# Edge-term rows fetched by SyncE in layer 0, last visit's rows by SyncE in layers 1 and 2, and the last superblock of a layer in two halves

### What does this kernel compute?

```python
h = h_in @ Wl
a = (h @ asl)[src_f] + (h @ adl)[dst_f] + ea_f @ (Wel @ ael)
a = jnp.where(a > 0, a, 0.2 * a)
m = jax.ops.segment_max(a, dst_f, num_segments=n)
ea = jnp.exp(a - m[dst_f])
denom = jax.ops.segment_sum(ea, dst_f, num_segments=n)
alpha = ea / denom[dst_f]
out = jax.ops.segment_sum(h[src_f] * alpha[:, None], dst_f, num_segments=n) + bl
mu = jnp.mean(out, axis=-1, keepdims=True)
var = jnp.var(out, axis=-1, keepdims=True)
out = (out - mu) * jax.lax.rsqrt(var + 1e-05) * gl + bel
```

### What does the change do?

In layer 0, the 62 rows of edge terms of superblocks 2 to 25 are fetched by SyncE, one DMA per row (`fetch_t`), from numbers that a small load brings (`load_chunks`); the gathers of the first two superblocks' edge terms stay with GpSimd. GpSimd gathers the rows of all 62 visits there. In layers 1 and 2, SyncE fetches the 62nd visit's rows of every superblock but the very last, whose 62nd visit is padding and is not gathered at all; GpSimd gathers 61. The last superblock of each layer is worked in two halves: the chain runs for the first 31 visits, then these visits, then the chain for the other 31 and their visits, so that a layer has 27 chains (`NU`) instead of 26. The functions on TensorE and ScalarE are split in the same way into `chain`, `visits` and `last_pair`. SyncE's waits for the two halves of `rdall` now stand on a semaphore each.

```diff
+NU = NSB + 1
+VT = NV - HG
+GW = -(-G // 8) * 8
...
-                    def load_sources(order, m_sb):
-                        sp.wait_ge(s["spix_loaded"], 16 * order + 1)
+                    def load_chunks(m_sb):
+                        sp.wait_ge(s["spix_loaded"], 16 * (m_sb - 2) + 1)
                         sp.sem_inc(s["sp_paused"], 1)
-                        sp.dma_start(spix[:, :], vsrc[bass.ds(m_sb * G + G - 1, 1), :]).then_inc(s["spix_loaded"], 16)
-
-                    def fetch_rows(g, order):
+                        sp.dma_start(spix, vchunk[0:1, bass.ds(m_sb * G, GW)]).then_inc(s["spix_loaded"], 16)
+
+                    def fetch_t(m_sb, h, stored):
+
+                        for b in range(2):
+                            sp.wait_ge(t_stored[b], 16 * stored[b])
+                            sp.sem_inc(s["sp_paused"], 1)
+                        sp.wait_ge(s["spix_loaded"], 16 * (m_sb - 2) + 17)
+                        sp.sem_inc(s["sp_paused"], 1)
+                        for r0 in range(0, G, 8):
+                            some = fetch[r0 % 16:r0 % 16 + 8]
+                            sp.load(some, rpix[0:1, 0, r0:r0 + 8])
+                            for r in range(r0, min(r0 + 8, G)):
+                                row = sp.snap(some[r - r0], min_val=0, max_val=NCH - 1)
+                                sp.dma_start(traw[r:r + 1, h, :], tnat[bass.ds(row, 1), :]).then_inc(t_gathered[h], 16)
+
+                    def load_sources(order, m_sb, h):
+                        sp.wait_ge(s["rpix_loaded"], 16 * order + 1)
+                        sp.sem_inc(s["sp_paused"], 1)
+                        sp.dma_start(rpix[:, h, :], vsrc[bass.ds(m_sb * G + G - 1, 1), :]).then_inc(s["rpix_loaded"], 16)
+
+                    def fetch_rows(g, order, h):
 
                         sp.wait_ge(s["slots_free"], 2 * g + 2)
                         sp.sem_inc(s["sp_paused"], 1)
-                        sp.wait_ge(s["spix_loaded"], 16 * order + 17)
+                        sp.wait_ge(s["rpix_loaded"], 16 * order + 17)
                         sp.sem_inc(s["sp_paused"], 1)
                         for r0 in range(0, P, 8):
                             some = fetch[r0 % 16:r0 % 16 + 8]
-                            sp.load(some, spix[0:1, r0:r0 + 8])
+                            sp.load(some, rpix[0:1, h, r0:r0 + 8])
                             for k in range(8):
                                 row = sp.snap(some[k], min_val=0, max_val=N - 1)
-                                sp.dma_start(ring[r0 + k:r0 + k + 1, G - 1, 0:ROW], table[bass.ds(row, 1), :])\
-                                    .then_inc(rows_fetched[k % 2], 16)
+                                sp.dma_start(ring[r0 + k:r0 + k + 1, h * G + G - 1, 0:ROW], table[bass.ds(row, 1), :])\
+                                    .then_inc(rows_fetched[h][k % 2], 16)
...
+                    def stored_for(m_sb):
+                        items = (m_sb + 1) * (EPS_ // 2)
+                        return [items + (EXTRA + 2) // 2, items + (EXTRA + 1) // 2]
...
+                    def load_tail(with_t):
+                        sp.dma_start(strow[0:HG, 0, :], struct[VT:NV, :]).then_inc(struct_loaded[0], 16)
+                        for f in range(2):
+                            sp.dma_start(flags[:, 0, f, 0:HG], perv[f:f + 1, VT:NV]).then_inc(struct_loaded[0], 16)
+                        if with_t:
+                            load_tail_ti()
+
+                    def load_tail_ti():
+                        sp.dma_start(tirow[0:HG, 0, :], tirows[VT:NV, :]).then_inc(ti_loaded[0], 16)
...
-                    def superblock(l, pr, h):
+                    def superblock(l, pr, h, fetches=True):
                         m_sb = 2 * pr + h
                         if isinstance(l, int):
                             store_ti(m_sb, h)
-                        sp.wait_ge(s["struct_used"], l * NSB + m_sb + 1)
+                            load_chunks(m_sb + 2)
+                        sp.wait_ge(s["struct_used"], l * NU + m_sb + 1)
                         load_rows(m_sb + 2, h, not isinstance(l, int))
-                        if h == 0:
-                            load_sources(l * NP2 + pr, m_sb + 2)
+                        inner = not isinstance(l, int)
+                        order = (l - 1) * (NSB - 1) + 2 * pr + h + 2
+                        if inner and fetches:
+                            load_sources(order, m_sb + 2, h)
                         for q in range(2):
                             next_rd(l, m_sb + 1, m_sb + 2, q)
-                        if h == 0:
-                            fetch_rows(l * NSB + m_sb + 2, l * NP2 + pr)
-
-                    with sp.Fori(0, NP2 - 1) as pr:
+                        if inner and fetches:
+                            fetch_rows(l * NSB + m_sb + 2, order, h)
+
+                    with sp.Fori(0, EPAIRS) as pr:
                         for h in range(2):
                             superblock(0, pr, h)
-                    for h in range(2):
-                        store_ti(NSB - 2 + h, h)
-                        sp.wait_ge(s["struct_used"], NSB - 2 + h + 1)
-                        load_rows(h, h, False)
-                        if h == 0:
-                            for q in range(2):
-                                next_rd(0, NSB - 1, 0, q)
+                            fetch_t(2 * pr + h + 2, h, stored_for(2 * pr + h + 2))
+                    with sp.Fori(EPAIRS, NP2 - 1) as pr:
+                        for h in range(2):
+                            superblock(0, pr, h)
+                            fetch_t(2 * pr + h + 2, h, T_STORES)
+                    store_ti(NSB - 2, 0)
+                    sp.wait_ge(s["struct_used"], NSB - 1)
+                    load_tail(False)
+                    for q in range(2):
+                        next_rd(0, NSB - 1, 0, q)
+                    store_ti(NSB - 1, 1)
                     for h in range(2):
                         sp.wait_ge(ti_stored[h], 16 * NP2 + 1)
-                    for h in range(2):
-                        load_ti(h, h)
+                    load_tail_ti()
+                    for h in (1, 0):
+                        sp.wait_ge(s["struct_used"], NU - h)
+                        load_rows(h, h, True)
                     with sp.Fori(1, L) as l:
                         store_table(l)
-                        load_sources(l * NP2 - 1, 0)
+                        load_sources((l - 1) * (NSB - 1), 0, 0)
                         sp.wait_ge(s["table_stored"], 16 * NQ * (l + 1))
-                        fetch_rows(l * NSB, l * NP2 - 1)
+                        fetch_rows(l * NSB, (l - 1) * (NSB - 1), 0)
                         for q in range(2):
                             next_rd(l, 0, 1, q)
-                        with sp.Fori(0, NP2 - 1) as pr:
+                        load_sources((l - 1) * (NSB - 1) + 1, 1, 1)
+                        fetch_rows(l * NSB + 1, (l - 1) * (NSB - 1) + 1, 1)
+                        with sp.Fori(0, NP2 - 2) as pr:
                             for h in range(2):
                                 superblock(l, pr, h)
                         for h in range(2):
-
-                            sp.wait_ge(s["struct_used"], l * NSB + NSB - 2 + h + 1)
...
+                            superblock(l, NP2 - 2, h, h == 0)
+                        sp.wait_ge(s["struct_used"], l * NU + NSB - 1)
+                        load_tail(True)
+                        for q in range(2):
+                            next_rd(l, NSB - 1, 0, q)
+                        for h in (1, 0):
+                            sp.wait_ge(s["struct_used"], l * NU + NU - h)
                             load_rows(h, h, True)
...
-                    def superblock(l, pr, h, fresh_wait, slots=None):
+                    def superblock(l, pr, h, last=False):
                         m_sb = 2 * pr + h
                         g = l * NSB + m_sb
+                        slots = G - (NV - NVIS) if last else G if isinstance(l, int) or h >= 2 else G - 1
                         pool.wait_ge(s["index_staged"], g + 1)
-                        for k in range(slots or G - 1 + h):
+                        for k in range(slots):
                             if k % HG == 0:
 
                                 pool.wait_ge(s["slots_free"], 2 * g + 1 + k // HG)
                                 pool.sem_inc(s["pool_paused"], 1)
                             p.indirect_dma_start(ring[:, h * G + k, 0:ROW], None, table,
                                                  bass.IndirectOffsetOnAxis(ixs[:, h, k:k + 1], 0))\
-                                .then_inc(gathered[h], 16)
-                        if fresh_wait is not None:
-
-
-                            for b in range(2):
-                                pool.wait_ge(t_stored[b], 16 * fresh_wait[b])
-                            pool.wait_ge(s["chunk_staged"], m_sb + 1)
-                            pool.sem_inc(s["pool_paused"], 1)
```

(137 more changed lines are left out.)

419 lines of the change are left out of this document (214 added, 205 removed).

### What does the profiler show before the change?

One profiled execution on the slowest core, in us unless ns is written; L12 is line 12 of the kernel. 1 busy time (PEld: TensorE's weight loads), 2 busy tenths in 40 slices (PEclk: granted clock), 3 DMA queues, 4 the chain that ended last, 5 costly groups with the idle time before them and its releaser, 6 DMA issues.

```text
span 6486.8 us, 155930 instructions
## 1 busy us (share of the span) xinstructions
PE 4106.8 (63%) x20821; PEld 3482.8 (54%) x20822; DVE 3571.8 (55%) x13782; ACT 1925.6 (30%) x6111; POOL 4618.2 (71%) x4862
## 2 busy tenths in 40 slices
PE   7777777787775446655556656644666555566564
PEld 7777777776774334444444444433444444444443
DVE  4555555555565545555555555564555555555557
ACT  2344334434432222222222222222222222222223
POOL 6677777777777277777777777727777777777772
PEclk6577666668665655555555555565555555555555
DMA  6444444444432122222222222212222222222221
GB/s 212 121 137 139 149 134 134 138 134 140 143 121 83 44 80 81 88 88 81 81 82 81 80 87 81 81 44 80 81 81 88 87 81 81 82 81 80 87 80 56
DMA packets 298585, 633.34 MB, mean 98 GB/s; under 512 B 124323, under 2 KB 171997, under 8 KB 298061
## 3 DMA queue, kind: packets, MB, share of 16 engines
q0 software_dynamic: 159152, 318.99, 17.8%
q1 hardware_dynamic: 77605, 198.31, 8.8%
q10 hardware_dynamic: 61304, 111.49, 5.2%
HBM read 604.84 MB, written 23.53 MB: 97 GB/s over the span
## 4 chain that ended last, share of the span: by engine, by line
POOL 47%; issue 21%; PE 19%; DVE 7%; ACT 3%; DMA 2%; DVEq 1%; ACTq 1%; POOLq 0%; SPq 0%
POOL ring L482 47%; PE bank L687 9%; PE bank L568 5%; PE bank L577 3%; ACT ring L918 2%; PE bank L632 1%; DVE hot L1225 1%; DMA rdall<-rdrows 1%; DVE nodes L1220 1%; DVEq L1220 1%; DMA ring<-table,ixs 1%; DVE nodes L1005 1%; DVE stats L1013 0%; DVE hbuf L1058 0%; DVE ring L1194 0%
## 5 line engine op out<-in xcount | busy, mean ns | idle before, releaser
L482 POOL DMA_INDIRECT ring<-table,ixs x4798 | 4554.8, 949 | 1711.2 <-issue 1683.4
L687 PE MATMUL bank<-ring,hot 128*128 x9672 | 2588.8, 435 | 503.4 <-DVE hot L1225 240.4
L687 PEld LDWEIGHTS bank<-ring,hot 128*128 128x128 f32 x9672 | 2115.3, 307 | 734.5 <-issue 724.6
L1220 DVE TENSOR_TENSOR nodes<-nodes,bank 128x134 f32 x4836 | 1425.2, 295 | 1321.5 <-PE bank L687 931.8
L918 ACT ACTIVATE ring<-ring,wcol x4836 | 1452.3, 388 | 148.3 <-DVE ring L1194 140.6
L1225 DVE TENSOR_SCALAR hot<-iota_row,rdcol 128x128 f32<-128x128 f32 x4836 | 1384.2, 305 | 77.0 <-issue 40.3
L907 ACT ACTIVATE wrow<-diff 62x128 f32<-62x128 f32 x78 | 24.1, 309 | 3376.9 <-DVE diff L1182 3376.9
L632 PE MATMUL bank<-dsplit,hot_t 128*128 x4836 | 707.3, 183 | 354.4 <-issue 105.0
L632 PEld LDWEIGHTS bank<-dsplit,hot_t 128*128 128x128 bf16 x4836 | 534.3, 116 | 643.0 <-issue 563.6
L645 PE MATMUL bank<-ident,scol 128*62 128x128 f32 x78 | 30.7, 393 | 997.1 <-DVE scol L1144 997.1
L645 PEld LDWEIGHTS bank<-ident,scol 128*62 128x62 f32 x78 | 10.0, 129 | 1001.5 <-issue 1001.5
(11 more groups left out here) (198 smaller groups left out, 1486.4 us busy)
## 6 DMA issues: line engine op xcount, KB each, us to landing
rdall<-rdrows SPq DMA_DIRECT2D x158, 992.0 KB
ea<-in_edge_attr ACTq DMA_DIRECT2D x197, 512.0 KB
ring<-table SPq DMA_DIRECT2D x4864, 0.5 KB
ring<-table,ixs POOLq DMA_INDIRECT x4798
table<-hbuf SPq DMA_DIRECT2D x36, 256.0 KB, 2.3
strow<-struct SPq DMA_DIRECT2D x80, 77.5 KB
tirow<-tirows SPq DMA_DIRECT2D x54, 93.0 KB
tnat<-tcol ACTq DMA_DIRECT2D x195, 12.0 KB
```

The lines of the kernel that those rows point to most:

```text
L482: p.indirect_dma_start(ring[:, h * G + k, 0:ROW], None, table, bass.IndirectOffsetOnAxis(ixs[:, h, k:k + 1], 0))\
L687: t.matmul(visit_sum(u), hot[:, u % 8, :], ring[:, bass.ds(h * G + q * HG + u, 1), :], start=True, stop=True)\
L1220: v.tensor_tensor(own, own, visit_sum(u), ALU.add)\
```

### What were the times without the change?

| | before |
|---|---|
| median of three runs | 6484.12 us |
| profiled execution, time / span | 6488.84 us / 6486.8 us |
| GpSimd (POOL) busy | 4618.2 us (71%) |
| TensorE (PE) busy | 4106.8 us (63%) |
| VectorE (DVE) busy | 3571.8 us (55%) |
| ScalarE (ACT) busy | 1925.6 us (30%) |
| row gathers by GpSimd, L482 | 4798, 949 ns each |
| row DMAs by SyncE, L321 | 4864 of 0.5 KB |
| edge-term gathers by GpSimd, L492 | 26 |
| mean granted TensorE clock | 0.56 |

### What was expected?

The prediction took GpSimd's gathers to bound every layer. Fewer gathers (51 us) and split layer ends (18 us) sum to 69 us, less 3 us for cold code: 6418 us, range 6403 to 6440 us.

### What happened to the run time?

Run time went down by 0.62%.

| | before | after |
|---|---|---|
| median | 6485.69 us (5 runs) | 6449.49 us (5 runs, 6437.64 to 6482.78) |
| profiled execution, span | 6486.8 us | 6481.0 us |
| start to chain 2 of layer 0 | 268.8 us | 271.2 us |
| chain 2 to chain 23 of layer 0 (21 superblocks) | 1623.5 us | 1689.4 us |
| chain 23 to chain 25 of layer 0 | 149.9 us | 125.5 us |

The ratio is 0.9938, interval 0.9922 to 0.9954: 36 us faster, where the forecast of 6418 us meant 66 (a sum of 69 less 3 for cold code). The stages are differences between the starts of the rows that begin a chain (L1144 before, L1239 after). The profiled execution is the slowest of the five, 33 us above the median, so its losses are larger than those of the median; the times spread over 45 us, where the kernel before spreads over 7. Layers 1 and 2 and the layer ends gained.

What follows compares the result with a forecast made beforehand.

Steps and rivals of the forecast that it cites:

- cold code: Code of the unrolled pair running cold; 3 us taken off the summed gain of 69 us.
- inside every layer GpSimd's gathers set the pace: All layers: a row gather every 1.25 us, 0.30 us between two, no other wait; edge-term gathers 1.58 us.
- every gather taken from GpSimd is worth its whole pitch: Gathers removed before a layer's 25th superblock save their full pitch: together 51 us over the three layers.
- 24 superblocks of layer 0: Layer 0: 23 edge-term gathers go (36 us), 12 row gathers come back (15 us): 21 us gained.
- 24 superblocks of layers 1 and 2: Layers 1 and 2 lose 12 gathers each on GpSimd: 15 us gained a layer.
- the three layer ends: The 26th superblock starts its first half earlier, without waiting for all rows: 6 us a layer, 18 us in all.
- the split gives most of the hidden wait back as a second chain: Layer ends: VectorE's 15.3 us wait goes, but two chains and two halves take 64 us; 6 us a layer remain.
- The rival forecast: Layers 1 and 2: SyncE lags, superblocks take about 78 us instead of 76, about 6500 us; chance of slower 0.04.

### Why was the prediction wrong?

It named a direction that came true and a size nearly twice too large: a gain of 66 us was forecast, 36 measured, and 10 when both kernels were timed again.

**The cause.** The step that failed is the first one, "inside every layer GpSimd's gathers set the pace", with what was drawn from it, that every gather taken from GpSimd is worth its whole pitch. It was read from layer 1 and holds in layers 1 and 2. In layer 0, where TensorE makes edge terms beside the visits, TensorE runs close behind GpSimd, and the forecast put it at nothing. In the kernel before, GpSimd gathered there almost without a pause, but had a lead of 21 to 55 us over the chains up to the 17th and of 9 us at the 21st; only the last three of 26 chains waited for rows. In the changed kernel GpSimd needed less time and TensorE more: the same 8198 matmuls of 21 superblocks kept TensorE busy for 1375.5 us instead of 1277.8, at a granted clock of 0.62 instead of 0.69. So TensorE set the pace, GpSimd stood 61 us without a free ring slot, and in the profiled execution layer 0's 24 superblocks took 36 us more (1891.3 against 1855.1 us), where 21 less were forecast.

What shows it: with three of four products of edge terms left out in both kernels, so that TensorE is quick enough in layer 0, these 24 superblocks shrink by 20.6 us, where 21 were forecast, and the change gains 66.4 us (6477.71 to 6411.27), with a spread of under 5 us. Leaving these products out saves 12 us in the kernel before and 68.5 us in the changed one. In us gained:

| part | forecast | measured, profiled execution | with three of four products left out in both |
|---|---|---|---|
| start to the first chain of layer 0 | 0 | -8 | -6 |
| 24 superblocks of layer 0 | 21 | -36 | 21 |
| 24 superblocks of layers 1 and 2 | 15 and 15 | 9 and 7 | 9 and 9 |
| the three layer ends | 18 | 34 | 35 |
| cold code of the unrolled pair | -3 | not isolated | not isolated |
| sum | 66 | 6 | 68 |

That the total of the last column meets the forecast is luck in part: layers 1 and 2 gave 12 us too little and the ends 17 too much. The later start, 8 us, was not forecast and no run isolates it.

Even at an unchanged clock the 21 us of layer 0 were not safe. An estimate: the two superblocks behind the 23rd chain took 125.5 us in the changed kernel, where they do not wait for GpSimd; added to the start of the 23rd chain in the kernel before, they end 24 us ahead of its 25th chain in one profile and 5 us in the other. That was the slack in which relief of GpSimd could show.

**The length of layer 0's stretch goes with the granted clock.** Nine profiles of kernels with the full work, 8198 matmuls each in the 21 superblocks (`rdall` is the destination numbers of the visits, broadcast to all partitions in two halves):

| kernel | granted clock | TensorE busy us | stretch us |
|---|---|---|---|
| before | 0.69 | 1277.8 | 1623.5 |
| layer 0's fetches and `rdall`'s waits as before | 0.66 | 1319.0 | 1647.5 |
| before, again | 0.65 | 1327.4 | 1655.4 |
| change, one semaphore for `rdall` in layer 0 | 0.64 | 1346.8 | 1672.2 |
| change, again | 0.63 | 1371.1 | 1688.2 |
| change | 0.62 | 1375.5 | 1689.4 |
| before, one idle wait more on VectorE | 0.61 | 1391.7 | 1703.6 |
| change, layer 0's fetches as before | 0.61 | 1399.5 | 1715.1 |
| before, semaphore pair for `rdall` | 0.60 | 1414.1 | 1725.5 |

The clock was not set by any experiment, so that it is the cause and not a companion is argued from TensorE's busy time for the same matmuls. GpSimd needs 77.5 us for a superblock of layer 0 in the changed kernel and 78.5 in the kernel before, 1628 and 1649 us for the 21; the 1623.5 us are shorter because GpSimd's lead shrank from 55 to 10 us meanwhile. The Trainium skill, "TensorE: Matmul & The Clock Gate", Part 1, says that the default is the low clock and that activity releases it. The trace does not agree here: a superblock in which TensorE was busy for 74.8 of 90.0 us stayed at 0.50, the 1.2 GHz level, throughout, with no pause of TensorE above 1.9 us, and the next one, busy for 56.3 of 70.4 us, had 0.77, a mix of both levels. The same part says that the point at which the clock first rises varies between runs of one kernel; whether that lies behind the 0.69 and 0.65 in two profiles of the kernel before, no run here shows.

**What lowered the clock in layer 0.** Not SyncE's fetch of edge-term rows: with it undone and layer 0 served as before, the kernel took 6523.81 us and the stretch 1715 us. An edit that the prediction passed over can do it: a second semaphore for the two halves of `rdall` and with it a second wait on VectorE. Put alone into the kernel before, it cost 46 us (6536.2 against 6490.53, stretch 1725.5 us at 0.60). A bare wait on a satisfied semaphore at the same place cost 48 us (6538.59 against 6490.77, stretch 1703.6 us at 0.61). With layer 0 served as before in the changed kernel, the stretch fell from 1715.1 to 1647.5 us when the second semaphore was taken out of all layers. But taken out of layer 0 of the changed kernel it gave nothing clear: the time was 0.9941 of the kernel before, against 0.9938 and 0.9976 with it, and the clock 0.64 against 0.62 and 0.63. So what keeps the changed kernel under the 0.65 to 0.69 of the kernel before stays open, and so does why one more instruction on VectorE goes with a lower clock of TensorE.

**The kernel before hid an unsteady stretch behind tight times.** Its stretch was 1623.5 us in one profile and 1655.4 in another, with spans of 6486.8 and 6481.0 us: the next superblocks, without edge terms, can be worked in 65 us against 78 us of gathers and make up the lag, so the variation does not reach the end. The change made GpSimd quicker, and what had been hidden came out as a spread of 45 to 60 us. The slack is small: in one series of 19 executions the kernel before, unedited, ranged from 6482 to 6521 us too.

**Layers 1 and 2 gained 9 and 7 us instead of 15 each.** The count was right, 12 gathers fewer. Two terms were left out. The chains begin 5.4 us on average after the last gather instead of 1.9, some 3 us a layer; SyncE now issues both `rdall` broadcasts while the last gathers are under way, and the 16 DMA engines are full for some 6 us then. And a gather comes every 1.2547 us instead of 1.2524 (mean distance of the gathers' starts in layers 1 and 2), some 3 us over 1464 gathers. That the broadcasts delay the last gathers was read from the trace and not isolated by a run; for the second no cause is shown.

**The layer ends gained more than forecast:** 10 and 9 us after layers 1 and 2 instead of 6, since the two halves with their chains took 59.7 us, not 64. The step "the split gives most of the hidden wait back as a second chain" is right in kind; of the 15.3 us of wait 10 came out as gain. The forecast took 9 us for a chain and 23 for a half's visits, 64 in all; a chain of 31 visits is a little shorter than one of 62 (7.9 us from its first step to L1303, against 8.2). Layer 0's end gave 15 us; GpSimd was ahead there, and the first half did not wait for rows.

**The rival forecast, that SyncE would not keep pace, did not come true.** It issued 128 rows in 67 us with 8 to 12 us to the next fetch. (Its price was too low as well: 2 us in each of 50 superblocks are 100 us, which makes about 6518 us and not 6500.) It was nearer than it looked: with one semaphore for both halves of `rdall` in layers 1 and 2, and layer 0 served as before, each of these layers took 1914 us instead of 1837 to 1839, and the chains waited for SyncE's rows.

### What carries over to other kernels?

Ask in every stage separately which wait ends last before the step that matters, and how far behind the next engine is. In layer 0 GpSimd hardly paused and yet no chain of the long stretch waited for it: two engines shared the pace, and relief of the one is worth at most the slack of the other. Tight times do not prove which engine sets them, since a later stage with slack can swallow the spread of an earlier one; relieve the steady engine and that spread shows. When a stage goes by TensorE at a granted clock that lies between its two levels on average, time it on several executions, and test small edits one by one: here even a bare wait on VectorE went with a lower clock.

### What did the runs show of the hardware that was not expected?

- A granted clock of 0.50 for a whole superblock of 90 us with TensorE busy for 83% of it, and of 0.77 in the next with the same 390 matmuls, 70 us.
- One wait more on VectorE per half superblock, on a semaphore long satisfied: layer 0's stretch 1703.6 us at a clock of 0.61, where two profiles without it show 1623.5 at 0.69 and 1655.4 at 0.65, and 48 us on the kernel's time. The mechanism is open.
- With 128 row DMAs of 512 bytes on SyncE's queue in every superblock, 66.9 to 67.3 us each time, GpSimd's indirect gathers came every 1.2547 us, against 1.2524 with such a fetch in every second superblock.
